# A routed feed-forward layer with a recurrence: expert rows scattered to their tokens and read back plainly, sums on VectorE, preparation reordered

## The diff under test

- Each row in `slot_rows` carries two more numbers, from which VectorE works out where a result belongs: row t of `expert_rows` for a token's first expert, row 4096 + t for its second. GpSimd scatters each block's two halves there as soon as they are ready (`indirect_dma_start`, rows of padding fall outside and are left out); SyncE's store in slot order is gone.
- SyncE reads the rows of a chunk back with two plain transfers (`fetch`): chunks 0 to 3 within the last steps of the loop, the others after it. x is added by a DMA that accumulates into the recurrence's rows (GpSimd's queue); the two other sums are VectorE's (`add_rows`), and SyncE stores the output (`give`).
- The search for the last block of each chunk (`last_blocks`) becomes a count of blocks by ring place.
- The running minimum (`clips`) and the recurrence's input (`inputs`) are cut in quarters of 256 columns, one a step.
- In the preparation the logits of the next chunk come before the gates of this one, the gates before the normalising and transposing of the chunk after next, the splits of the weights and the products `gated` partly earlier.

The diff, cut to its core:

```diff
+EXTRA = 4
+YROWS = TOPK * TOK
+NOWHERE = 4 * TOK
+EARLY = 4
+SETTLED = 23
...
-GATES = ((), (), (0, 1), (2, 3), (4, 5), (6,), (7,), ())
-
-
-def news(u):
-
-    return slice(sum(NEWEST[:u]), sum(NEWEST[:u + 1]))
+GATES = ((), (), (0, 1), (2, 3), (4,), (5,), (6, 7), ())
+SPLITS = ((0,), (1, 2), (3,), (4,), (5,), (6,), (7,), ())
...
+        def freed(of, n):
+
+            return of[:, 4 * n * P + n // 2:4 * n * P + n // 2 + CT * P]
...
-            def keep(at):
-                i = at.slot(-3, RING)
-                to = sp.snap(going[(at.u - 5) % BODY], min_val=0, max_val=SLOTS)
-                sp.wait_ge(s_y, at.plus(-2))
-                sp.dma_start(rows_at(ys_dram, to), y[:, i, :, :].bitcast(I32)).then_inc(s_yst[i], 16)
+            def fetch(n):
+
+                sp.wait_ge(s_h, (n + 1) * CT + 1)
+                yr = ys_dram.rearrange("(k c p) h -> p k c h", k=TOPK, p=P)
+                for k, of in enumerate((gx, xnT)):
+                    sp.dma_start(freed(of, n).rearrange("p (c h) -> p c h", h=P), yr[:, k, n * CT:(n + 1) * CT, :]).then_inc(s_back[n], 16)
...
-                if at.has(-4):
-                    i = at.slot(-4, RING)
-                    sp.wait_ge(s_yst[i], at.quarter(-4) * 16 + 16)
-                    sp.sem_inc(s_stored, 1)
-                if at.has(-3):
-                    keep(at)
+                if at.static and 0 <= at.plus(0) - LOOPED < EARLY:
+                    if at.plus(0) == LOOPED:
+                        for i in range(RING):
+                            sp.wait_ge(s_scat[i], 16 * HALVES * ((SETTLED + RING - 1 - i) // RING))
+                    fetch(at.plus(0) - LOOPED)
...
+            orr = out.rearrange("b (c p) h -> p (b c) h", p=P)
+            acc = mult[:].rearrange("p (c h) -> p c h", h=P)
+
+            def give(n):
+                sp.wait_ge(s_sum, n + 1)
+                sp.dma_start(orr[:, n * CT:(n + 1) * CT, :], acc[:, n * CT:(n + 1) * CT, :]).then_inc(s_out, 16)
+
+            sp.wait_ge(s_until, 1)
+            for n in range(2):
+                give(n)
+            for i in range(RING):
+                sp.wait_ge(s_scat[i], sp.value_load(until[0:1, i:i + 1], min_val=16 * HALVES * 8, max_val=16 * HALVES * 10))
+                sp.sem_inc(s_done, 1)
+            for n in range(EARLY, CHUNKS):
+                fetch(n)
+            for n in range(2, CHUNKS):
+                give(n)
+            sp.wait_ge(s_out, 16 * CHUNKS)
...
+            own.mark(g.memset(rows[:, :, P + 1:P + 2], float(TOK // 2)))
+            own.mark(g.iota(rows[:, :, P + 2:P + 3], [[P, NC], [1, 1]], base=TOK, channel_multiplier=1, allow_small_or_imprecise_dtypes=True))
+            own.mark(g.iota(left[:], [[-1, RING]], base=RING - 1, channel_multiplier=0, allow_small_or_imprecise_dtypes=True))
...
+            acc = mult[:].rearrange("p (c h) -> p c h", h=P)
+            for j in range(NBLK):
+                at = At(j // BODY, j % BODY)
+                pool.wait_ge(s_y, j + 1)
+                for h in range(HALVES):
+                    g.indirect_dma_start(out=ys_dram, in_=y[:, at.slot(0, RING), h, :], in_offset=None,
+                                         out_offset=bass.IndirectOffsetOnAxis(ap=idx[:, at.slot(0, BODY), h:h + 1], axis=0),
+                                         bounds_check=YROWS - 1, oob_is_err=False)\
+                        .then_inc(s_scat[at.slot(0, RING)], 16)
+                n, after = divmod(j - FIRST - 2, CT)
+                if after == 0 and n >= 1:
+                    n -= 1
                     pool.wait_ge(s_h, (n + 1) * CT + 1)
-                g.dma_start(freed(decay, n).rearrange("p (c h) -> p c h", h=P), xr[:, n * CT:(n + 1) * CT, :]).then_inc(s_sumx[n], 16)
-                pool.wait_ge(s_stored, done[n])
-                pool.sem_inc(s_chunk, 1)
-                for k, of in enumerate((gx, xnT)):
-                    for c in range(CT):
-                        g.indirect_dma_start(out=freed(of, n)[:, c * P:(c + 1) * P].bitcast(I32), out_offset=None, in_=ys_dram,
-                                             in_offset=bass.IndirectOffsetOnAxis(ap=posu[:, n * CT + c, k:k + 1], axis=0))\
-                            .then_inc((s_sum0, s_sum1)[k][n], 16)
-
-            def give(n):
-                whole = mult[:, n * CT * P:(n + 1) * CT * P]
-                pool.wait_ge(s_h, (n + 1) * CT + 1)
-                for of, landed, count_of in ((decay, s_sumx[n], 16), (gx, s_sum0[n], 16 * CT), (xnT, s_sum1[n], 16 * CT)):
-                    pool.wait_ge(landed, count_of)
-                    own.mark(g.tensor_tensor(whole, whole, freed(of, n), ALU.add))
-                    own.sync()
-                part = slice(n * CT, (n + 1) * CT)
-                g.dma_start(orr[:, part, :], whole.rearrange("p (c h) -> p c h", h=P)).then_inc(s_out[n], 16)
-
-            for n in range(CHUNKS + 1):
-                if n < CHUNKS:
-                    fetch(n)
-                if n >= 1:
-                    give(n - 1)
-            for n in range(CHUNKS):
-                pool.wait_ge(s_out[n], 16)
+                    part = slice(n * CT, (n + 1) * CT)
+                    g.dma_start(acc[:, part, :], xr[:, part, :], accum_op=ALU.add).then_inc(s_xadd[n], 16)
+            n = CHUNKS - 1
+            pool.wait_ge(s_h, NC + 1)
+            g.dma_start(acc[:, n * CT:, :], xr[:, n * CT:, :], accum_op=ALU.add).then_inc(s_xadd[n], 16)
...
+                for e in SPLITS[g]:
+                    split(e)
                 for n in ((3, 4), (5, 6), (7,))[g] if g < 3 else ():
                     deviation(n)
-                if g + 2 < CHUNKS:
-                    normalise(g + 2)
-                    to_xnT(g + 2)
-                if g < CHUNKS - 1:
-                    split(g)
-                if g == CHUNKS - 2:
-                    split(CHUNKS - 1)
                 if g == 1:
                     eng.wait_ge(s_bT, 1)
                     eng.wait_ge(s_bclear, 2)
@@ -635,6 +631,9 @@
                     eng.wait_ge(s_half, 1)
                 for q in GATES[g]:
                     gates(q)
+                if g + 2 < CHUNKS:
+                    normalise(g + 2)
+                    to_xnT(g + 2)
...
+                own.mark(v.tensor_copy(rows[:, part, P + 3], topi[:, :, 0]))
...
-                own.mark(v.tensor_scalar(lastr[:], count[:, 1:, :], -1.0, None, ALU.add))
-                own.sync()
-                own.mark(v.tensor_scalar(lastr[:], lastr[:], BLK.bit_length() - 1, None, ALU.arith_shift_right))
-                own.sync()
-                own.mark(v.tensor_copy(lastb[:], lastr[:]))
-                own.sync()
-                for n in range(0, CHUNKS, 2):
-                    both = (P, 2, NEW, E)
-                    own.mark(v.tensor_tensor(lastp[:], lastb[:, n:n + 2, :].unsqueeze(2).broadcast_to(both),
-                                             at_block[:].unsqueeze(1).broadcast_to(both), ALU.is_equal))
-                    own.sync()
-                    own.mark(v.tensor_tensor(lastp[:], lastp[:], at_place[:].unsqueeze(1).broadcast_to(both), ALU.mult))
-                    own.sync()
-                    own.mark(v.tensor_reduce(untilf[:, n:n + 2], lastp[:].rearrange("p g i e -> p g (i e)"), axis=AX.X, op=ALU.max))
-                    own.sync()
-                v.tensor_copy(until[:], untilf[0:1, :]).then_inc(s_until, 1)
+                own.mark(v.tensor_scalar(quarters[:], left[:], queued[0:1, len(UPDATES):len(UPDATES) + 1], None, ALU.add))
+                own.sync()
+                own.mark(v.tensor_scalar(quarters[:], quarters[:], RING.bit_length() - 1, None, ALU.arith_shift_right))
+                own.sync()
+                v.tensor_scalar(until[:], quarters[:], float(16 * HALVES), None, ALU.mult).then_inc(s_until, 1)
...
+                if g == CHUNKS - 1:
+                    gated(3)
                 for n in ((3, 4), (5, 6), (7,))[g] if g < 3 else ():
                     stats(n)
                 if g in UPDATES:
                     table(UPDATES.index(g))
-                if g == 4:
-                    gated(0)
                 place_rows(g)
                 if g + 2 < CHUNKS:
                     inverse(g + 2)
-                if g == 3:
+                if g == 2:
                     softplus()
                 if g + 1 in UPDATES:
                     enqueue(UPDATES.index(g + 1))
-                if g < CHUNKS - 1:
-                    lows(g)
-                if g in (5, 6):
-                    gated(g - 4)
-                if g == CHUNKS - 2:
-                    lows(CHUNKS - 1)
+                for e in SPLITS[g]:
+                    lows(e)
+                if g in (3, 4, 6):
+                    gated((3, 4, 6).index(g))
             table(len(UPDATES) - 1)
-            gated(3)
             last_blocks()
...
-            def clips(b):
-                if isinstance(b, int):
-                    part, edge = slice(place(b * TIME), place(b * TIME) + TIME), slice(place(b * TIME) - 1, place(b * TIME))
```

(138 more changed lines are left out.)

12 lines of the change are left out of this document (removed).

## The program it belongs to

```python
xn = layernorm(x)
# recurrence
gate_x = sigmoid(block_diag(xn, ig_w, ig_b)); gate_a = sigmoid(block_diag(xn, ag_w, ag_b))
log_a = -8.0 * gate_a * softplus(a_param); a = exp(log_a)
normed = xn * gate_x * sqrt(clip(1 - exp(2 * log_a), 1e-7))
p = cumprod(a, axis=1); prefix = clip(concat([1, p[:, :-1]]), 1e-7)
h = prefix * cumsum(normed / prefix, axis=1)
# experts
topv, topi = top_k(xn @ gate_w + gate_b, 2); probs = softmax(topv)
for e in range(8):
    we = sum(probs * (topi == e))
    z = (xn @ w1[e] + b1[e]) * (xn @ w2[e] + b2[e])
    ffn += we * (silu(z @ wg[e] + bg[e]) @ w3[e] + b3[e])
out = x + h + ffn
```

## The kernel as it stood

| | |
|---|---|
| median of 3 launches | 377.42 us (376.79 to 380.4) |
| profiled execution: time, span | 377.57 us, 375.8 us |
| busy: PE, PEld, DVE, ACT, POOL | 245.5, 220.1, 233.8, 210.2, 186.9 us |
| chain that ended last, by engine | PE 30%, POOL 27%, DVE 14%, issue 13%, ACT 10% |
| chain, by line | POOL L544 8%, POOL L535 8% and 8%, PE L1121 to L1123 5% each |
| granted clock of TensorE, mean | 0.866 of full speed |
| issue to landing: `decay<-L_attn_x`, 256 KB; `expert_rows<-rows`, 128 KB | 3.9 us; 2.9 us |

### Its profile

The page is one execution under the profiler, slowest core; times in us unless marked ns, Lnnn a source line. Parts: engine busy times, 40 slices in busy tenths (PEclk is TensorE's granted clock), DMA queues, the critical chain, the costliest instruction groups (busy, mean ns, idle before and its releaser), DMA issues.

```text
span 375.8 us, 7040 instructions
## 1 busy us (share of the span) xinstructions
PE 245.5 (65%) x1788; PEld 220.1 (59%) x1789; DVE 233.8 (62%) x790; ACT 210.2 (56%) x513; POOL 186.9 (50%) x201
## 2 busy tenths in 40 slices
PE   0424554754606998998989898989989897530000
PEld 0323232332206898998989897988889896520000
DVE  3665668468873666688867886788797879300000
ACT  5333453766492676777768686876667675400000
POOL 8267777777740000000000000788887888878780
PEclk9999988776675899999999999999899999855555
DMA  6913443413953657879768866997979887231310
GB/s 171 267 47 103 120 129 113 126 36 109 199 180 127 239 187 251 291 255 325 262 211 283 302 211 228 338 328 245 326 256 314 295 287 228 79 91 35 98 42 28
DMA packets 57897, 72.92 MB, mean 194 GB/s; under 512 B 12272, under 2 KB 44816, under 8 KB 57872
## 3 DMA queue, kind: packets, MB, share of 16 engines
q1 hardware_dynamic: 51776, 59.95, 48.8%
q0 software_dynamic: 5376, 12.66, 11.4%
q10 hardware_dynamic: 720, 0.02, 0.1%
HBM read 18.88 MB, written 12.67 MB: 84 GB/s over the span
## 4 chain that ended last, share of the span: by engine, by line
PE 30%; POOL 27%; DVE 14%; issue 13%; ACT 10%; SPq 2%; DMA 2%; DVEq 0%; POOLq 0%; ACTq 0%
POOL mult L544 8%; POOL gx L535 8%; POOL xnT L535 8%; PE bank L1121 5%; PE bank L1123 5%; PE bank L1122 5%; PE bank L1064 4%; PE bank L1073 3%; PE bank L1166 2%; PE bank L1167 2%; PE bank L1165 2%; PE bank L1036 2%; POOL decay L530 1%; DVE wt L852 1%; POOL out L547 1%
## 5 line engine op out<-in xcount | busy, mean ns | idle before, releaser
L510 POOL DMA_INDIRECT slot_rows<-rows,posu x64 | 67.1, 1048 | 26.3 <-issue 18.0
L535 POOL DMA_INDIRECT gx<-expert_rows,posu x32 | 34.7, 1084 | 71.6 <-SPq L413 62.1
L1121 PE MATMUL bank<-xh,w 128*128 128x256 f32 x156 | 48.9, 314 | 15.1 <-DVE xl L984 15.0
L1121 PE MATMUL bank<-zh,wgs 128*128 128x256 f32 x156 | 48.2, 309 | 2.4 <-DVE zl L988 2.2
L1165 PE MATMUL bank<-w3t,sh 128*128 x156 | 43.7, 280 | 8.4 <-issue 4.6
L674 ACT ACTIVATE rows<-bank,bst 128x256 f32<-128x256 f32 x78 | 32.7, 470 | 28.1 <-PE bank L1123 26.4
L1123 PE MATMUL bank<-xl,w 128*128 128x256 f32 x156 | 45.7, 293 | 0.0
L1122 PE MATMUL bank<-xh,w 128*128 128x256 f32 x156 | 45.5, 292 | 0.0
L1123 PE MATMUL bank<-zl,wgs 128*128 128x256 f32 x156 | 44.9, 288 | 0.0
L1122 PE MATMUL bank<-zh,wgs 128*128 128x256 f32 x156 | 44.8, 287 | 0.0
L988 DVE TENSOR_TENSOR zl<-rows,zh 128x512 fp32r<-128x512 f32 x39 | 31.3, 802 | 20.7 <-ACT zh L679 20.6
(11 more groups left out here) (170 smaller groups left out, 697.7 us busy)
## 6 DMA issues: line engine op xcount, KB each, us to landing
w<-wt SPq DMA_DIRECT2D x39, 512.0 KB
wgs<-wt SPq DMA_DIRECT2D x39, 512.0 KB
rows<-slot_rows SPq DMA_DIRECT2D x39, 130.0 KB, 2.5
expert_rows<-rows SPq DMA_DIRECT2D x39, 128.0 KB, 2.9
mult<-L_ffn_w SPq DMA_DIRECT2D x24, 128.0 KB, 3.1
rows<-L_attn_x SPq DMA_DIRECT2D x8, 256.0 KB, 5.9
mult<-L_ffn_wg SPq DMA_DIRECT2D x8, 256.0 KB, 3.4
decay<-L_attn_x POOLq DMA_DIRECT2D x8, 256.0 KB, 3.9
```

The source lines that it names most:

```text
L510: g.indirect_dma_start(out=slots_dram, in_=rows[:, c, :], in_offset=None, out_offset=bass.IndirectOffsetOnAxis(ap=posu[:, c, k:k + 1], axi ...
L535: g.indirect_dma_start(out=freed(of, n)[:, c * P:(c + 1) * P].bitcast(I32), out_offset=None, in_=ys_dram, in_offset=bass.IndirectOffsetOnA ...
L1121: t.matmul(dst, w_hi, hi, start=start, stop=False)
```

## Expected

The prediction saw GpSimd alone holding the end, its gathers and adds slowing the loop, and a late product delaying the first block. 377.4 - 18.5 (end) - 4 (loop) - 7 (preparation) gave about 348 us, between 336 and 360.

## Measured

Faster: a run takes 16.9% less time than it did.

The changed kernel takes 316.75 us (313.57 to 319.82, median of 4) against 378.12 us of the kernel before (376.79 to 380.4). The ratio of the two is given as 0.8312, 95% interval 0.8249 to 0.8375; it compares only the launches of the changed kernel at a granted clock of 0.91 (median 314.3 us) and leaves out the slower ones at 0.89 to 0.90, of which the profiled one, with its span of 318.0 us, is the longest. The forecast was 348 us between 336 and 360.

What follows compares the result with a forecast made beforehand.

Steps and rivals of the forecast that it cites:

- all three places: The end, the loop and the preparation, where the change was said to act: 18.5, 4 and 7 us less.
- The step on the end: After the last expert block: tail 43.4 to about 25 us without GpSimd's gathers and sums, 18 to 19 us less.
- The step on the loop: Expert blocks: 6 us over the last 16, some back from reads and adds, cut scans help, scatters cost; 4 us less.
- The rival of the prediction: Loop: scatters crowd the weight copies, blocks take over 6 us instead of 5.1, time 383 us; slower given 0.02.
- The step on the preparation: Before the first block: product gx about 5 us earlier, search for last blocks gone, logits earlier; 7 us less.

## Review

### Why the prediction was right in direction and wrong in size

The forecast was faster, 348 us; measured were 316.75. The direction and all three places were right; each of the three terms was too small (18.5, 4 and 7 us forecast; 28.9, 11.3 and 17.6 measured between the traces), and the time fell 19 us below the range.

**Main cause of the outcome.** Half of the gain is the end. Before, GpSimd worked alone for the last 43.4 us: gathers of single tiles, its own sums, its own stores and then its closing DRAIN. Now the results are scattered as the blocks finish, the sums of half of the chunks are done inside the loop, the reads of the other half begin 4.4 us before the last result, and what is left is two scatters, the DMA that adds x, VectorE's additions and six stores: 14.5 us. No run puts the gathers back, so this part is read from the two traces; with only the sums back on GpSimd the end took 21.5 us. The second is the preparation: with its old order put back and everything else as changed, the kernel took 336.86 us, 22 more by the ratios than with the new order (17 between the profiled executions), and its first block started 20.2 us later. The third is the loop, where cutting the scans in quarters is worth 6 us (whole again: 321.07 us; from block 6 to block 30 121.6 us against 115.5).

**The step on the end (43.4 to about 25 us, gain 18 to 19).** Right that GpSimd's gathers and sums leave the end; wrong in the path that takes their place and in the time behind the last store. The prediction let the last block's scatters land first, 5 us after its result, then SyncE issue eight reads and the last of them land near 14, so that the last store was issued after 16. It was issued after 11.8: the last two of the 39 blocks hold no rows, the reads do not wait for them and start 4.4 us before the last result, and all have landed 7.8 us after it. What was waited for at the end is a transfer that the prediction's sum left out, the accumulating DMA of x for the last chunk: it stands behind the empty blocks' scatters in GpSimd's program, 3.1 us after the last result, and took 7.2 us. The rows it adds to were finished at 293.3 us, 13 us before it was issued, and the last read had landed 2.6 us before it did; issued earlier it might save about that much (an estimate from this trace; no run tried it). The other miss was the 9 us from the last store's issue to the end of the span, which the prediction read off the kernel before and carried over as fixed. It was 2.7 us. Of those 9 us, 5.87 were a DRAIN, an instruction with which GpSimd closes its program and which no busy time counts; it began once its last store had landed. With the stores alone moved from GpSimd to SyncE in the old kernel (371.23 us) the DRAIN stayed and lasted 7.3 us; with the sums put back on GpSimd in the new kernel (323.74 us) it came back at the end with 7.2 us. In the changed kernel GpSimd's last issue ends at 308.0 of 318.0 us, 7.2 us ahead of the end of VectorE's last addition, and the DRAIN is over at 317.36, just before the wait for the last store (317.63), so it costs nothing.

**The step on the loop (4 us).** The prediction took the gain to be gathers and sums that slow the last 16 blocks by 0.4 us each, plus an unsized part for the cut scans. Measured between block 6 and block 30: 126.7 us before, 115.5 after, 121.6 with the scans whole again. Taking out the 6.1 us of the quarters, 5 of the 11.2 us remain for the return. They do not lie spread over the blocks beside the gathers, as the prediction had it: with the scans whole but the return new, one block takes 4.6 us where it took 8.42 (GpSimd's additions stand in it), and the three at the turns of the loop 5.1 to 5.2 where they took 6.15 to 6.30, while one with a scan takes 7.6 in place of 6.4; why those, was not separated. What was mis-sized is the cut. The prediction named it and gave it no number, though it could be read: blocks with a whole scan took 6.37 us, three times, two of the three with a whole product 5.26, and their undisturbed neighbours 4.6. VectorE is busy four fifths of the loop, so a single operation of 2.35 us cannot be hidden in one block, and four of 0.75 can. The rival of the prediction, scatters that crowd out the weight copies until a block takes over 6 us, did not come: 332 to 337 matmuls in 39 us with scatters, 329 and 333 in 41 without, although the DMA share rose from 0.75 and 0.77 to between 0.80 and 0.88.

That GpSimd's additions hurt the old loop is seen on single operations in the trace of before. The first row is GpSimd's, the second VectorE's, of a kind that takes 0.27 to 0.29 us elsewhere:

```profile
260.80 1.67 POOL L544 TENSOR_TENSOR mult<-mult,xnT 128x512 f32<-128x512 f32 x1
261.27 1.36 DVE L946 TENSOR_TENSOR decay<-decay,xnT  x1
```

VectorE's instruction ends at 262.6 just after GpSimd's at 262.5. The Trainium skill, "SBUF — State Buffer", section "SBUF: two separate sides", calls the port pair shared by the two engines an exclusive lock, held for a whole instruction, against a VectorE instruction with two inputs in SBUF when GpSimd's reads SBUF too; the trace agrees with its 1.36 us. What that costs in sum is not shown: with GpSimd's additions in the changed loop the stretch behind block 30 took 61.2 us, and 55.6 to 60.2 in four kernels with the same loop and the additions on VectorE.

**The step on the preparation (7 us).** The prediction followed only the last link, the product on VectorE that the exponentials waited 7.88 us for; it gave that 5 us and left 2 for the earlier logits and the missing search together. The link was sized well: moved back alone, it cost 4.2 us of start and 6 us of time. What failed is the price of the order of the chunks. The product moved from 98.1 to 79.5 us, not by 5, and most of that came from before it: the routing of the last chunk already started 13.3 us earlier (90.3 to 77.0), as each chunk took less: from the first to the last routing 61.4 us instead of 74.8. In the old order the next chunk's logits stood on TensorE behind the transposes of the chunk after it and behind the gates, and so behind ScalarE's and VectorE's normalising, and the next routing waited for them. Moving only those logits back cost 4.1 us of start and 6 us of time. The whole old order cost 20.2 us of start; the rest, some 12 us, lies in ScalarE's and VectorE's order (gates ahead of normalising, splits one chunk earlier) or in the parts acting together, and stays open. The missing search for last blocks, which the prediction counted, gave nothing: it had kept VectorE busy for 6.7 us while ScalarE's work set the start, and with the old order and without it the way from the last product to the first block was 14.2 us, as before.

### What to carry to other kernels

When work moves off the engine that ends last, its fixed end goes with it: read what that engine does between its last transfer and the end of the span before calling that time fixed, and leave it to run beside other engines' last work. In a stage of equal rounds, compare the start of the same operation in each round (here the routing of every chunk) rather than the last link of the chain; an order that costs 2 us a round is not seen in that link. An operation longer than the slack of a round costs its excess each time; cut it to pieces that fit. And a transfer that does not need the last round (here the addition of x) should not stand behind that round's work in its engine's program.

### What the runs showed of the hardware

GpSimd ends its program with a DRAIN of 5.87, 7.23 and 7.26 us in the three profiles where it had the last work, and it is counted in no busy time. In the changed kernel it lasted 12.24 us from 305.12, beside the last transfers, and ended 0.3 us before the wait for the last store, which set the end. An accumulating DMA of 256 KB into the recurrence's rows took a median of 5.9 us to land in the changed kernel, 7.2 us at its busy end; the plain one of before took 3.9. Plain reads of the same size took 4.4 us in the changed kernel and 5.0 to 7.0 at its busy end, so what the accumulation itself adds was not separated.
